# Two quantile searches: sixteen thresholds per round at their end, and a bracket from samples for the second

## The chip, the cores and the metric

The kernel runs on one core of a Trainium2 chip. Its engines are TensorE (PE; PEld is its weight load), VectorE (DVE), ScalarE (ACT), GpSimd (POOL) and SyncE (SP, which issues DMA here). Times are device microseconds (us) of the core; a profile is one execution, taken by the hardware profiler.

## The reference

A graph layer is followed by a feed-forward layer with quantised activations. Each activation matrix is scaled by its own 0.995 quantile, and that quantile is what the changed code looks for, once for the 10000 x 1024 inputs of the feed-forward layer and once for its 10000 x 64 hidden values:

```python
def _quant_act_int8(x):
    amax = jnp.maximum(jnp.quantile(jnp.abs(x), 1.0 - BOUNDARY_RANGE), EPS)
    s = QMAX / amax
    q = jnp.clip(jnp.round(x * s), QMIN, QMAX) / s
    return x + jax.lax.stop_gradient(q - x)
...
    h = _layernorm(x, ln_g, ln_b)
    h = _qlinear(h, w1)
    h = jax.nn.gelu(h, approximate=False)
    out = _qlinear(h, w2)
    return out
x = x + _L0_gnn_ref(_layernorm(x, axis=-1), edge_index, L0_gnn_W, L0_gnn_b)
x = x + _L0_ffn_ref(_layernorm(x, axis=-1)[None], L0_ffn_ln_g, L0_ffn_ln_b, L0_ffn_w1, L0_ffn_w2)[0]
```

`w1` (64 x 1024) and `w2` (1024 x 64) are made ternary (-1, 0, 1 times a scale) inside the kernel.

## The kernel before

The program is a chain of blocks; every engine waits at the end of a block until all have ended it.

1. The graph layer walks 79 tiles of 128 rows. It also keeps, for each tile and partition, the eight largest of the feed-forward inputs (`cand`, 128 x 632).
2. **First search** (block at L1252). `Search.round` halves an interval: DVE counts in each partition the candidates that reach a threshold (`trial`), PE adds the 128 counts with a matmul against ones (`sum_up`, L739), and DVE makes the next threshold in two small steps (L715, L719). Seven rounds count all 632 columns; then DVE takes the eight largest values below the interval's top in each partition (`near`), and twelve more rounds count only these eight. In the same block the ternary weights are made (POOL) and turned (PE), and SP issues 2 weight loads, 8 loads of feed-forward inputs (`h2_buf`) and, in `load_resident`, 28 loads of 0.5 MB that keep rows of `x1` in SBUF for the last stage.
3. A block that searches all values if a flag says that the candidates don't do (`full`, not entered here).
4. **Hidden stage** (79 tiles). DVE scales and rounds each tile (L1612, L1619), PE turns and multiplies it, ACT applies GELU into `G` (rows: 2 x 64 hidden units, columns: tokens), DVE takes the eight largest absolute values of every 64 tokens (L1628, L1629), and POOL copies these 16 values into `cand2` (L1533; 128 x 640). Ahead of the first tile DVE makes the scales `kap` and the sums of the ternary `w1` (`w1sum`, L1605, L1606). SP loads the tiles from 8 on as buffers come free.
5. **Second search** (block at L1655) over `cand2`: 31 halvings of the bit pattern of the value, 16 rounds over 640 columns (L1679), then 15 rounds over `near` (L1703). SP issues the last 12 loads of `load_resident`. Again a flag leads to a block that searches all of `G` (`fullg`, not entered here).
6. **Last stage.** DVE quantises `G`, PE multiplies by `w2`, DVE adds the rows of `x1` (L1888), ACT's queue stores the result; rows that are not kept in SBUF are loaded again.

`st.link(...)` marks a DVE instruction whose end the next DVE instruction waits for.

## Time and profile before

| | us |
|---|---|
| three timed runs | 1406.11, 1406.43 (median), 1406.82 |
| the profiled execution, its own time | 1408.08 |
| its span in the profile | 1406.3 |
| first search and what follows, to the hidden stage's first DVE step | 1041.6 to 1081.9 |
| hidden stage | 1081.9 to 1202.2 |
| second search, first DVE step to the quantile | 1202.2 to 1251.3 |
| last stage, from its first DVE step | 1253.3 to 1406.3 |

| engine | busy us (share of the span) |
|---|---|
| PE | 1132.1 (81%) |
| DVE | 1220.2 (87%) |
| ACT | 736.0 (52%) |
| POOL | 628.2 (45%) |

The shares are means over stages with different limits, so they say little about one stage; stretches of the span and the instructions in order of time say more. All stretches are counted from the start of the span.

### The profile page before, as it was taken

How to read it: one execution, taken by the hardware profiler on the slowest of the kernel's cores; microseconds unless marked ns; L12 is line 12 of the kernel's file. 1: busy time of each engine (PE TensorE's matmuls, PEld its weight loads, DVE VectorE, ACT ScalarE, POOL GpSimd, SP SyncE). 2: the span in 40 equal slices, each digit the busy share in tenths (PEclk: the TensorE clock that was granted, in tenths of full speed). 3: DMA queues.
4: the chain of work that ended last, by engine and by line, in shares of the span. 5: the costliest groups of instructions: out<-in, count | busy, mean ns of one | idle time of the engine just before them, and what ended most of it. 6: DMA issues, size and time to landing. Idle time of an engine off the chain costs nothing. (4 is left out here: it accounts for less than half of the span.)

```text
span 1406.3 us, 24143 instructions
## 1 busy us (share of the span) xinstructions
PE 1132.1 (81%) x6934; PEld 601.1 (43%) x6934; DVE 1220.2 (87%) x2644; ACT 736.0 (52%) x973; POOL 628.2 (45%) x393
## 2 busy tenths in 40 slices
PE   3599998999999999999999999999912888222322
PEld 3455554544444444444444454444411666110000
DVE  8778899898989899999999898989867999777887
ACT  7455555566566666565656666666621999100000
POOL 1245654656566565656565656656523223000000
PEclk8799999999999999999999999999955999655555
DMA  4345535545465555555554545454339998439999
GB/s 153 121 136 174 184 122 162 180 159 185 158 185 164 182 176 179 179 172 186 163 180 159 184 163 181 164 187 156 137 135 408 388 373 316 180 114 391 418 418 393
DMA packets 90377, 294.12 MB, mean 209 GB/s; under 512 B 13628, under 2 KB 13636, under 8 KB 90340
## 3 DMA queue, kind: packets, MB, share of 16 engines
q1 hardware_dynamic: 72036, 231.72, 47.7%
q10 hardware_dynamic: 11264, 40.97, 7.2%
q0 software_dynamic: 7040, 21.00, 5.1%
q8 instruction: 17, 0.28, 0.1%
q14 instruction: 20, 0.16, 0.0%
HBM read 149.74 MB, written 122.92 MB: 194 GB/s over the span
## 5 line engine op out<-in xcount | busy, mean ns | idle before, releaser
L909 PE MATMUL prod<-Whi,yhi 128*128 128x512 f16 x1264 | 377.3, 380 | 6.6 <-PEq L394 2.8
L909 PE MATMUL prod<-Wlo,yhi 128*128 128x512 f16 x1264 | 376.5, 380 | 0.0
L909 PE MATMUL prod<-Whi,ylo 128*128 128x512 f16 x1264 | 376.4, 379 | 0.0
L831 POOL TENSOR_TENSOR rows_b<-rows_b,lng 128x1024 f32<-128x1024 f32 x79 | 188.8, 2390 | 94.6 <-ACT rows_b L857 93.7
L303 POOL TENSOR_TENSOR rows_b<-rows_a,rows_b 128x1024 f16<-128x1024 f32 x40 | 85.3, 2132 | 255.8 <-ACT rows_b L291 249.1
L833 POOL TENSOR_TENSOR rows_b<-rows_b,lnb 128x1024 f32<-128x1024 f32 x79 | 188.7, 2388 | 6.2
L909 PEld LDWEIGHTS prod<-Wlo,yhi 128*128 128x128 f16 x1264 | 123.9, 98 | 150.1 <-issue 1.6
L909 PEld LDWEIGHTS prod<-Whi,ylo 128*128 128x128 f16 x1264 | 123.8, 98 | 149.6 <-issue 0.8
L909 PEld LDWEIGHTS prod<-Whi,yhi 128*128 128x128 f16 x1264 | 119.6, 98 | 144.6 <-issue 14.0
L951 DVE SCALAR_TENSOR_TENSOR mask<-rows_b,brk 128x1024 f32<-128x1024 f32 (+1 forms) x75 | 149.5, 1993 | 1.9 <-ACT rows_b L866 1.9
L281 ACT ACTIVATE rows_a<-rows_a,cf_x 128x1024 f32<-128x1024 f32 x79 | 97.9, 1240 | 89.3 <-DVE cf_x L242 89.3
L857 ACT ACTIVATE rows_b<-x,cf_e 128x1024 f32<-128x1024 f32 x79 | 98.1, 1242 | 66.2 <-DVE cf_e L983 66.2
L332 PE MATMUL zT<-ident,rows_a 128*128 128x128 f32 x632 | 119.4, 283 | 13.5 <-ACT rows_a L281 9.3
L1849 PE MATMUL o_po<-w2T,o_q 64*128 64x512 bf16 x158 | 45.1, 614 | 104.4 <-DVE o_q L1875 104.4
L968 DVE SCALAR_TENSOR_TENSOR x<-prod,dout,rows_a 128x1024 f32<-128x1024 f32 x79 | 101.1, 1280 | 19.9 <-PE prod L909 15.5
L333 PE MATMUL zT<-hit,rows_a 128*128 128x128 f16 x632 | 114.1, 221 | 0.0
L332 PEld LDWEIGHTS zT<-ident,rows_a 128*128 128x128 f32 x632 | 90.0, 142 | 41.0 <-issue 28.4
L953 DVE MAX8 top<-mask 128x8 f32<-128x1024 f32 (+1 forms) x79 | 97.0, 1228 | 7.1
L269 DVE TENSOR_TENSOR ylo<-zT,yhi 128x1024 f16<-128x1024 f32 x79 | 94.6, 1197 | 6.7 <-ACT yhi L297 6.7
L1585 ACT ACTIVATE x_resident<-h_pT,h_pos 128x1024 bf16<-128x1024 bf16 x79 | 85.8, 1107 | 16.8 <-PE h_pT L1543 15.4
L297 ACT ACTIVATE yhi<-zT 128x1024 f16<-128x1024 f32 x79 | 79.5, 1006 | 26.8 <-PE zT L333 26.8
L881 ACT ACTIVATE junk_layers<-rows_b,nhigh 128x1024 bf16<-128x1024 f32 (+1 forms) x75 | 86.2, 1149 | 12.7 <-DVEq L1007 3.9
(304 smaller groups left out, 1755.1 us busy)
## 6 DMA issues: line engine op xcount, KB each, us to landing
rows_a<-in_x SPq DMA_DIRECT2D x78, 512.0 KB, 4.5
x_rows<-x SPq DMA_DIRECT2D x78, 512.0 KB, 2.9
h_rows<-rows_b SPq DMA_DIRECT2D x78, 512.0 KB, 4.5
x_resident<-h_rows SPq DMA_DIRECT2D x78, 512.0 KB, 5.3
rows_a<-rows_b SPq DMA_DIRECT2D x160, 128.0 KB, 2.4
x_resident<-x_rows SPq DMA_DIRECT2D x40, 512.0 KB, 14.9
out_rows<-x_resident ACTq DMA_DIRECT2D x40, 512.0 KB, 5.7
o_x<-x_rows SPq DMA_DIRECT2D x38, 512.0 KB, 6.7
```

The lines of the kernel that those rows point to most:

```text
L269: nc.vector.tensor_tensor(ylo[:, t.odd, :], zT[t.odd][:, :], yhi[:, t.odd, :], ALU.subtract)\
L281: nc.scalar.activation(z32[:, t.odd, :], xs[:, t.slot, :], ACT.Identity, bias=cf["x"][:, t.slot, 1:2], scale=cf["x"][:, t.slot, 0:1]).then ...
L332: nc.tensor.matmul(o, z32[:, t.odd, dd], ident[:, :], start=True, stop=False, is_transpose=True)
L333: last = nc.tensor.matmul(o, zst[:, t.po, t.odd, dd], sel, start=False, stop=True)
L831: nc.gpsimd.tensor_tensor(hs[:, b.slot, :], hs[:, b.slot, :], lng[:, :], ALU.mult).then_inc(S["h1_ready"], 1)
L833: nc.gpsimd.tensor_tensor(hs[:, b.slot, :], hs[:, b.slot, :], lnb[:, :], ALU.add).then_inc(S["h2_ready"], 1)
L857: nc.scalar.activation(hs[:, b.slot, :], x1[:, b.odd, :], ACT.Identity, bias=cf["e"][:, b.slot, 1:2], scale=cf["e"][:, b.slot, 0:1]).then_ ...
L881: nc.scalar.activation(junk[0:rows, :], v[0:rows, :], ACT.Sign, bias=nhigh[0:rows, 0:1], accum_out=over[0:rows, bass.ds(t.t, 1)]).then_inc ...
L909: last = nc.tensor.matmul(prod[t.odd][:, hh], y[:, t.odd, dd], W[:, d, hh], start=(d == 0 and y is yhi and W is Whi), stop=(d == DC - 1 an ...
L951: st.link(v.scalar_tensor_tensor(out=mask[0:rows, :], in0=v_in[0:rows, :], scalar=brk[0:rows, 1:2], in1=v_in[0:rows, :], op0=ALU.is_le, op ...
L953: st.link(v.max(top8[0:rows, t.slot, :], mask[0:rows, :]))
L968: v.scalar_tensor_tensor(out=x1[:, b.odd, :], in0=prod[b.odd][:, :], scalar=dout[:, bass.ds(b.t, 1)], in1=xs[:, b.slot, :], op0=ALU.mult, ...
```

## The change

Both searches end differently. Instead of one threshold per round, a round `split` lays 16 thresholds (`ways`) over the interval that is left. DVE compares the eight values of `near` with all 16 in one instruction (128 x 128 results), adds them to 16 counts, PE sums the 16 columns over the partitions, and DVE counts how many of the 16 totals reach the rank and makes the next 16 thresholds. One such round stands for four halvings: the first search ends with 3 of them in place of 12 rounds, the second with 4 in place of 15.

The second search changes at its start too. POOL now writes `cand2` in another order (all largest values first, then all second ones). PE turns the five 128 x 128 chunks of `cand2` over the partitions into PSUM (`spread`), DVE takes the eight largest of five sets of 125 values in every partition, PE adds up the sets' eighth values, and their mean is the interval's lower edge (`low`). The values above it are turned into whole numbers (`whole`), and 5 rounds over 640 columns follow in place of 16. ACT counts the values above both edges; the flag of the full search now has four conditions.

The sums of the ternary `w1` move from the head of the hidden stage to the end of the first search's DVE program, as three adds. POOL makes the tables `ways_less` and `ways_unit` in the first block and an fp32 identity at the head of the hidden stage.

```diff
+        def first_ways(self, st, low, r):
+            st.link(nc.vector.tensor_scalar(self.ways[:, :], ways_less[:, r, :], low, float(WAYS ** (r + 1)), ALU.add, ALU.add))
+        def split(self, dve, st, total, n, r, aside=None):
+            v = nc.vector
+            shape = list(self.hits.shape)
+            st.link(v.tensor_tensor(self.hits[:, :, :], self.near[:, :].unsqueeze(1).broadcast_to(shape),
+                                    self.ways[:, :].unsqueeze(2).broadcast_to(shape), ALU.is_ge))
+            with nc.allow_low_precision(reason="sums of at most eight ones"):
+                v.tensor_reduce(self.many[:, :], self.hits[:, :, :], AX, ALU.add).then_inc(self.counted, 1)
+            if r:
+                st.link(v.tensor_scalar(self.pre[:, :], ways_less[:, r - 1, :], self.ways[:, 0:1], None, ALU.add))
+            if aside:
+                aside()
+            dve.wait_ge(self.summed, n + 1)
+            st.link(v.tensor_scalar(self.picked[:, :], total, self.k[:, 0:1], None, ALU.is_ge, ALU.add,
+                                    accum_out=self.passed[:, 0:1]))
+            if r:
+                st.link(v.scalar_tensor_tensor(out=self.ways[:, :], in0=ways_unit[:, r - 1, :], scalar=self.passed[:, 0:1],
+                                               in1=self.pre[:, :], op0=ALU.mult, op1=ALU.add))
+            else:
+                st.link(v.tensor_scalar(self.trial[:, 0:1], self.ways[:, 0:1], self.passed[:, 0:1], -1.0, ALU.add, ALU.add))
+        def sum_ways(self, pe, total, n):
+            pe.wait_ge(self.counted, n + 1)
+            nc.tensor.matmul(total, ones16[:, :], self.many[:, :], start=True, stop=True).then_inc(self.summed, 1)
...
-        WBITS, WIDE = 19, 7
+        WBITS, WIDE, SPLITS = 19, 7, 3
+        assert WIDE + 4 * SPLITS == WBITS
         find = Search(c, "range1", 1, top_bit=WBITS - 1, whole=True)
-        psum = ps(c, "range1_sums", [P, 8])
+        find.prepare(c, "range1", near)
...
+                for r in range(4):
+                    nc.gpsimd.iota(ways_less[:, r, :], [[WAYS ** r, WAYS]], base=-WAYS ** (r + 1), channel_multiplier=0,
+                                   allow_small_or_imprecise_dtypes=True).then_inc(s_pool, 1)
+                for r in range(3):
+                    nc.gpsimd.memset(ways_unit[:, r, :], float(WAYS ** (r + 1))).then_inc(s_pool, 1)
...
-                for n in range(WIDE, WBITS):
-                    find.round(dve, st, psum[:, 0:1], n, lambda cnt, thr: v.tensor_scalar(
-                        junk[:, 0:8], near[:, :], thr, None, ALU.is_ge, ALU.add, accum_out=cnt), aside=aside.get(n))
-                st.link(v.tensor_scalar(find.trial[:, :], find.trial[:, :], -0.5, 2.0 ** -23, ALU.add, ALU.mult))
+                dve.wait_ge(s_pool, 9)
+                find.first_ways(st, edge[:, 0:1], SPLITS - 1)
+                for n in range(SPLITS):
+                    find.split(dve, st, psum[:, 0:WAYS], WIDE + n, SPLITS - 1 - n, aside=aside.get(WIDE + n))
+                st.link(v.tensor_scalar(find.trial[:, :], find.trial[:, :], 2.0 ** -23, None, ALU.mult))
                 st.link(v.scalar_tensor_tensor(out=amax[:, 0:1], in0=find.trial[:, :], scalar=step[:, 0:1], in1=brk[:, 0:1],
                                                op0=ALU.mult, op1=ALU.add))
+                dve.wait_ge(s_tc, 1)
+                st.link(v.tensor_tensor(w1half[:, :, :], w1T[:, 0:4, :], w1T[:, 4:8, :], ALU.add))
+                st.link(v.tensor_tensor(w1half[:, 0:2, :], w1half[:, 0:2, :], w1half[:, 2:4, :], ALU.add))
+                st.link(v.tensor_tensor(w1sum[:, :], w1half[:, 0, :], w1half[:, 1, :], ALU.add))
...
+                    nc.gpsimd.memset(identf[:, :], 0.0).then_inc(s_id, 1)
+                    pool.wait_ge(s_id, 7)
+                    nc.gpsimd.affine_select(out=identf[:, :], in_=identf[:, :], compare_op=ALU.not_equal, fill=1.0, base=0,
+                                            pattern=[[-1, P]], channel_multiplier=1).then_inc(s_id, 1)
...
-                        rows, n = (H, 8) if t.last else (P, 16)
+                        rows, n = (H, 1) if t.last else (P, 2)
                         wait_alone(pool, s_top, t.half + 1)
-                        nc.gpsimd.tensor_copy(cand2[0:rows, bass.ds(t.half * 16, n)], top16[0:rows, t.po, 0:n]).then_inc(s_c, 1)
+                        nc.gpsimd.tensor_copy(by_order[0:rows, bass.ds(t.half * 2, n), :],
+                                              top16[0:rows, t.po, 0:8 * n].rearrange("p (a k) -> p a k", k=8)).then_inc(s_c, 1)
...
-                    st.link(v.tensor_tensor(kap[:, 1:2], kap[:, 3:4], gam[:, 0:1], ALU.mult))
-                    st.link(v.tensor_reduce(w1sumf[:, :], w1T[:, :, :].rearrange("p k h -> p h k"), AX, ALU.add))
-                    v.tensor_copy(w1sum[:, :], w1sumf[:, :]).then_inc(s_kap, 1)
+                    v.tensor_tensor(kap[:, 1:2], kap[:, 3:4], gam[:, 0:1], ALU.mult).then_inc(s_kap, 1)
...
+            BITS2, WIDE2, SPLITS2 = 21, 5, 4
+            assert WIDE2 + 4 * SPLITS2 == BITS2
+            find = Search(c, "range2", 1, top_bit=BITS2 - 1, whole=True)
...
+                @block.scalar
+                def _(act):
+                    act.wait_ge(s_parts, 2)
+                    nc.scalar.activation(signs[:, :], whole[:, :], ACT.Sign, accum_out=held[:, 0:1]).then_inc(s_held, 1)
+                    act.wait_ge(s_held, 1)
+                    nc.scalar.activation(signs[:, :], whole[:, :], ACT.Sign, bias=far[:, 0:1], accum_out=held[:, 1:2]).then_inc(s_held, 1)
...
+                    for k in range(ALL // P):
+                        last = nc.tensor.matmul(spread[:, k * P:(k + 1) * P], cand2[:, k * P:(k + 1) * P], identf[:, :],
+                                                start=True, stop=True, is_transpose=True)
+                    last.then_inc(s_pe, 1)
+                    pe.wait_ge(s_parts, 1)
+                    nc.tensor.matmul(pmean[:, :], ones[:, :], sam[:, :], start=True, stop=True).then_inc(s_pe, 1)
...
+                    by_chunk = spread[:, :].rearrange("p (k u) -> p k u", u=P)
+                    for n in range(SETS):
+                        last = v.max(sam[:, n * 8:n * 8 + 8], by_chunk[:, :, n * SET:(n + 1) * SET])
+                    last.then_inc(s_parts, 1)
+                    dve.wait_ge(s_pe, 2)
+                    st.link(v.tensor_reduce(low[:, 1:2], pmean[:, :].rearrange("p (a k) -> p k a", k=8)[:, 7, :], AX, ALU.add))
+                    st.link(v.tensor_scalar(low[:, 0:1], low[:, 1:2], 1.0 / (SETS * P), None, ALU.mult))
+                    st.link(v.tensor_scalar(step[:, 0:1].bitcast(I32), low[:, 0:1].bitcast(I32), 0x7F800000, None, ALU.bitwise_and))
+                    st.link(v.tensor_scalar(step[:, 0:1], step[:, 0:1], 2.0 ** -60, None, ALU.max))
+                    st.link(v.reciprocal(step[:, 1:2], step[:, 0:1]))
+                    st.link(v.tensor_scalar(step[:, 1:2], step[:, 1:2], 2.0 ** 23, None, ALU.mult))
+                    v.tensor_scalar(whole[:, :], spread[:, :], low[:, 0:1], step[:, 1:2], ALU.subtract, ALU.mult).then_inc(s_parts, 1)
...
+                    for n in range(WIDE2):
                         find.round(dve, st, psum[:, 0:1], n, lambda cnt, thr: v.tensor_scalar(
+                            junk[:, :], whole[:, :], thr, None, ALU.is_ge, ALU.add, accum_out=cnt), first=(n == 0), aside=aside.get(n))
...
-                    for n in range(ROUNDS - LEFT, ROUNDS):
-                        find.round(dve, st, psum[:, 0:1], n, lambda cnt, thr: v.tensor_scalar(
-                            junk[:, 0:8], near[:, :], thr, None, ALU.is_ge, ALU.add, accum_out=cnt),
-                            aside=lost_some if n == ROUNDS - LEFT + 2 else None)
-                    st.link(v.tensor_copy(amax[:, 1:2], find.trial[:, 0:1].bitcast(F32)))
...
+                    st.link(v.scalar_tensor_tensor(out=edge[:, 2:3], in0=edge[:, 0:1], scalar=step[:, 2:3], in1=low[:, 0:1],
+                                                   op0=ALU.mult, op1=ALU.add))
+                    dve.wait_ge(s_parts, 3)
+                    v.tensor_scalar(junk[:, 0:2 * PAIRS], cand2[:, 7 * 2 * PAIRS:ALL], edge[:, 2:3],
+                                    None, ALU.is_ge, ALU.add, accum_out=above[:, 1:2]).then_inc(s_parts, 1)
...
+                    held_totals()
+                    find.first_ways(st, edge[:, 0:1], SPLITS2 - 1)
+                    for n in range(SPLITS2):
+                        find.split(dve, st, psum[:, :], WIDE2 + n, SPLITS2 - 1 - n, aside=aside.get(WIDE2 + n))
+                    st.link(v.scalar_tensor_tensor(out=amax[:, 1:2], in0=find.trial[:, :], scalar=step[:, 2:3], in1=low[:, 0:1],
+                                                   op0=ALU.mult, op1=ALU.add))```

The first place is DVE at the end of the second search. Before, one round over `near` is four rows, and 15 such rounds stand there one after the other (the `flags` row stands in the third alone):

```order
L1703 TENSOR_SCALAR r2_masked,range2_count<-range2_near,range2_trial 128x8
L710 TENSOR_SCALAR range2_bit<-range2_bit 128x2
L1700 TENSOR_SCALAR flags<-range2_lost_sums 128x1
L715 SCALAR_TENSOR_TENSOR range2_less<-range2_sums,range2_rank,range2_bit 128x1
L719 SCALAR_TENSOR_TENSOR range2_trial<-range2_trial,range2_less,range2_bit 128x1
```

After the change a round is six rows (with one of the rows on `range2_chk`), and four such rounds stand there, the last of them without the row on `range2_ways_less`:

```order
L742 TENSOR_TENSOR range2_hits<-range2_near,range2_ways 128x128
L745 TENSOR_REDUCE range2_counts<-range2_hits 128x16
L747 TENSOR_SCALAR range2_ways_less<-ways_less,range2_ways 128x16
L1795 TENSOR_SCALAR range2_chk<-range2_totals 128x1
L751 TENSOR_SCALAR range2_picked,range2_passed<-range2_sums,range2_rank 128x16
L754 SCALAR_TENSOR_TENSOR range2_ways<-ways_unit,range2_passed,range2_ways_less 128x16
```

PE's sum lies between the second row and the fifth, as it lay between the first row and the row on `range2_less` before.

The second place is the start of the second search on DVE, after the change. Before, the rounds over 640 columns began right behind four memsets; now these rows stand ahead of them:

```order
L1771 MAX r2_sample<-range2_spread 128x8 x5
L1774 TENSOR_REDUCE range2_low<-range2_sample_sums 128x1
L1775 TENSOR_SCALAR range2_low<-range2_low 128x1
L1776 TENSOR_SCALAR range2_step<-range2_low 128x1
L1777 TENSOR_SCALAR range2_step<-range2_step 128x1
L1778 RECIPROCAL range2_step<-range2_step 128x1
L1779 TENSOR_SCALAR range2_step<-range2_step 128x1
L1780 TENSOR_SCALAR r2_whole<-range2_spread,range2_low,range2_step 128x640
L1800 TENSOR_SCALAR r2_hits,range2_count<-r2_whole,range2_trial 128x640
```

All but the last are new; PE's five turns stand ahead of the first and its sum of the samples between the first and the second.

The third place is DVE at the head of the hidden stage, before:

```order
L1604 TENSOR_TENSOR kap<-kap,gam 128x1
L1605 TENSOR_REDUCE h_w1sumf<-w1T 128x64
L1606 CAST h_w1sum<-h_w1sumf 128x64
L1612 TENSOR_SCALAR x1_resident<-x1_resident,kap 128x1024 x2
L1619 TENSOR_SCALAR x1_resident<-x1_resident 128x1024
```

and the end of the first search on DVE, after the change, where three rows do what the second and the third row above did:

```order
L1445 SCALAR_TENSOR_TENSOR amax<-range1_trial,range1_step,brk 128x1
L1448 TENSOR_TENSOR ffn_w1_sums<-w1T 128x256
L1449 TENSOR_TENSOR ffn_w1_sums<-ffn_w1_sums 128x128
L1450 TENSOR_TENSOR w1_sums<-ffn_w1_sums 128x64
```

The sums of `w1` so moved across the end of a block.

## Rows read from the trace of the kernel before

**Rows 1.** Stretches (start:end): busy us of each engine, granted PE clock, DMA share, GB/s

```profile
1060.00:1075.00 15.00, 4.42 (x32) 3.19 (x32) 11.45 (x67) 1.62 (x2) 6.36 (x5) 0.50 1.03 409
...
1115.00:1130.00 15.00, 13.35 (x187) 10.57 (x185) 15.00 (x34) 14.36 (x22) 3.87 (x6) 1.00 0.99 374
...
1202.00:1215.00 13.00, 1.29 (x7) 0.72 (x7) 10.29 (x39) 0.00 (x0) 0.00 (x0) 0.58 0.92 355
...
1300.00:1350.00 50.00, 14.92 (x52) 3.17 (x52) 42.55 (x70) 0.00 (x0) 0.00 (x0) 0.50 1.03 419
```

**Rows 2.** SP's issues in order of time: start us, us, what, count

```profile
1048.16 31.78 SPq L1214 DMA_DIRECT2D x_resident<-x_rows  x28
...
1202.13 6.25 SPq L1214 DMA_DIRECT2D x_resident<-x_rows  x12
```

**Rows 3.** DVE in order of time, first search's end to the hidden stage

```profile
1061.86 0.22 DVE L1388 TENSOR_SCALAR_CACHE_REDUCE junk_range<-range_near,range_trial 128x8 f32<-128x8 f32 x1
...
1075.69 0.22 DVE L1392 SCALAR_TENSOR_TENSOR amax<-range_trial,range_step,brk 128x1 f32<-128x1 f32 x1
1081.92 0.15 DVE L1600 TENSOR_SCALAR kap<-amax 128x1 f32<-128x1 f32 x1 [6.01 <-PEq L1405]
...
1082.89 1.01 DVE L1605 TENSOR_REDUCE h_w1sumf<-w1T 128x64 f32<-128x512 bf16 x1
...
1084.05 1.41 DVE L1612 TENSOR_SCALAR x_resident<-x_resident,kap 128x1024 f32<-128x1024 f32 x2
```

**Rows 4.** DVE in order of time, second search

```profile
1202.21 0.06 DVE L693 MEMSET range_trial<- 128x1 int32 x1 [0.63 <-PEq L1485]
...
1202.50 0.88 DVE L1679 TENSOR_SCALAR_CACHE_REDUCE r_masked<-cand,range_trial 128x640 bf16<-128x640 f32 x1
...
1230.57 0.15 DVE L1682 TENSOR_SCALAR range_edge<-range_trial 128x1 int32<-128x1 int32 x1
...
1234.24 0.22 DVE L1703 TENSOR_SCALAR_CACHE_REDUCE r_masked<-range_near,range_trial 128x8 bf16<-128x8 f32 x1
...
1246.75 0.22 DVE L1703 TENSOR_SCALAR_CACHE_REDUCE r_masked<-range_near,range_trial 128x8 bf16<-128x8 f32 x1
...
1247.33 0.22 DVE L715 SCALAR_TENSOR_TENSOR range_less<-range_sums,range_rank,range_bit 128x1 int32<-128x1 f32 x1 [0.27 <-PE range_sums L739]
...
1247.84 0.22 DVE L1703 TENSOR_SCALAR_CACHE_REDUCE r_masked<-range_near,range_trial 128x8 bf16<-128x8 f32 x1
...
1251.11 0.15 DVE L1706 COPY amax<-range_trial 128x1 f32<-128x1 f32 x1
1253.32 0.15 DVE L1860 TENSOR_SCALAR kap<-amax 128x1 f32<-128x1 f32 x1 [2.06 <-PEq L1717]
```

**Rows 5.** The page's costliest groups: count, busy us, mean ns, idle before

```profile
L332 PE MATMUL zT<-ident,rows_a 128*128 128x128 f32 x632 | 119.4, 283 | 13.5 <-ACT rows_a L281 9.3
...
L968 DVE SCALAR_TENSOR_TENSOR x<-prod,dout,rows_a 128x1024 f32<-128x1024 f32 x79 | 101.1, 1280 | 19.9 <-PE prod L909 15.5
```

**Rows 6.** DVE in order of time, three single instructions

```profile
1043.50 0.61 DVE L1338 TENSOR_SCALAR range_whole<-cand,brk,range_step 128x632 f32<-128x632 f32 x1
...
1060.69 0.82 DVE L1383 MAX8 range_near<-junk_range 128x8 f32<-128x632 f32 x1
...
1094.82 0.23 DVE L1628 MAX8 h_top<-h_abs 128x8 f32<-128x64 f32 x1 [2.43 <-ACT h_abs L1579]
```

**Rows 7.** ACT and PE in order of time, one instruction each from the first search

```profile
1041.65 0.82 ACT L1264 ACTIVATE x_resident<-cand,nlow 128x632 f32<-128x632 f32 x1 [5.90 <-PEq L1053]
...
1059.80 0.59 PE L1307 MATMUL range_above_sums<-range_above,ones 128*128 128x1 f32 x2 [1.81 <-DVE junk_range L1378]
```

**Rows 8.** POOL in order of time: head and end of the hidden stage

```profile
1083.13 0.29 POOL L1526 TENSOR_SCALAR_AFFINE_SELECT h_ident<-h_ident 128x128 bf16<-128x128 bf16 x1 [0.15 <-POOL h_pos L1524]
...
1194.14 1.11 POOL L1533 COPY cand<-h_top 128x16 f32 x1 [1.68 <-DVE h_top L1629]
...
1199.46 0.20 POOL L1533 COPY cand<-h_top 128x16 f32<-128x16 f32 x1 [2.09 <-DVE h_top L1629]
```

More of the change, by code:

```diff
@@ L1210, in build @@
     s_res = sem(first, "x1_resident_loaded")
+    WAYS = 16
+    w1sum = sb(first, "w1_sums", [P, H], BF16)
+    ways_less, ways_unit = sb(first, "ways_less", [P, 4, WAYS]), sb(first, "ways_unit", [P, 3, WAYS])
     def load_resident(sp, lo, hi):
@@ L1298, in _ @@
                 nc.tensor.matmul(psum[:, 0:2], ones[:, :], part[:, :], start=True, stop=True).then_inc(s_tot, 1)
-                for n in range(WBITS):
+                for n in range(WIDE + SPLITS):
                     if n == 3:
@@ L1305, in _ @@
                     if n == WIDE:
[L1306 to L1310 removed]
+                        pe.wait_ge(s_part, 3)
+                        nc.tensor.matmul(pab[:, 0:1], ones[:, :], above[:, 0:1], start=True, stop=True).then_inc(s_tot, 1)
+                        pe.wait_ge(s_part, 4)
+                        nc.tensor.matmul(plost[:, 0:1], ones[:, :], above[:, 1:2], start=True, stop=True).then_inc(s_tot, 1)
+                    if n == WIDE + 1:
                         pe.wait_ge(s_pool, 2)
[L1312 removed]
+                        pe.wait_ge(s_tq, 1)
                         for k in range(DC):
@@ L1675, in _ @@
                     st = Steps(dve, s_dve)
+                    v.memset(far[:, :], 0.5 - float(1 << BITS2))
+                    v.memset(find.k[:, :], float(RANK2))
                     find.start(st)
-                    st.link(v.memset(find.k[:, :], float(RANK2)))
-                    for n in range(ROUNDS - LEFT):
-                        find.round(dve, st, psum[:, 0:1], n, lambda cnt, thr: v.tensor_scalar(
-                            junk[:, :], cand2[:, :], thr, None, ALU.is_ge, ALU.add, accum_out=cnt), first=(n == 0))
@@ L1688, in _ @@
-                    v.tensor_scalar(junk[:, 0:2 * PAIRS], cand2[:, :].rearrange("p (t k) -> p t k", k=8)[:, :, 7], low,
-                                    None, ALU.is_ge, ALU.add, accum_out=above[:, 1:2]).then_inc(s_above, 1)
-                    dve.wait_ge(s_above, 2)
-                    st.link(v.scalar_tensor_tensor(out=masked[:, :], in0=cand2[:, :], scalar=high, in1=cand2[:, :],
-                                                   op0=ALU.is_le, op1=ALU.mult))
+                    dve.wait_ge(s_pe, 1)
@@ new lines, in _ @@
+                    for n in range(WIDE2):
+                        find.round(dve, st, psum[:, 0:1], n, lambda cnt, thr: v.tensor_scalar(
+                            junk[:, :], whole[:, :], thr, None, ALU.is_ge, ALU.add, accum_out=cnt), first=(n == 0), aside=aside.get(n))
+                    v.tensor_tensor(edge[:, 0:1], find.trial[:, :], find.bit[:, 1:2], ALU.subtract)
+                    st.link(v.tensor_tensor(edge[:, 1:2], find.trial[:, :], find.bit[:, 1:2], ALU.add))
+                    v.tensor_scalar(junk[:, :], whole[:, :], edge[:, 1:2], None, ALU.is_ge, ALU.add, accum_out=above[:, 0:1])\
+                        .then_inc(s_parts, 1)
@@ new lines, in _ @@
+                    st.link(v.scalar_tensor_tensor(out=edge[:, 2:3], in0=edge[:, 0:1], scalar=step[:, 2:3], in1=low[:, 0:1],
[3 more added lines that the diff above has]
+                                    None, ALU.is_ge, ALU.add, accum_out=above[:, 1:2]).then_inc(s_parts, 1)
+                    st.link(v.scalar_tensor_tensor(out=masked[:, :], in0=whole[:, :], scalar=edge[:, 1:2], in1=whole[:, :],
+                                                   op0=ALU.is_lt, op1=ALU.mult))
@@ L1693, in _ @@
                     st.link(v.max(near[:, :], masked[:, :]))
-                    v.tensor_scalar(above[:, 2:3], near[:, 7:8], low, None, ALU.is_ge).then_inc(s_above, 1)
-                    dve.wait_ge(s_aboves, 1)
+                    dve.wait_ge(s_parts, 4)
+                    v.tensor_scalar(above[:, 2:3], near[:, 7:8], edge[:, 0:1], None, ALU.is_ge).then_inc(s_parts, 1)
+                    dve.wait_ge(s_pe, 4)
                     st.link(v.tensor_tensor(find.k[:, :], find.k[:, :], pab[:, 0:1], ALU.subtract))
-                    def lost_some():
-                        dve.wait_ge(s_aboves, 2)
-                        st.link(v.tensor_scalar(flags[:, 2:3], plost[:, 0:1], 0.0, None, ALU.is_gt))
```

120 lines of the change are left out of this document (75 added, 45 removed).

## The prediction

> **What bounds the kernel now.** The page's shares are no help: DVE is busy for most of the span, but the change touches two short stretches in which one engine waits for another, instruction by instruction. I first read the stretches of the span [rows 1]. Beside the first search the DMA engines are full (share 1.03, 409 GB/s). In the hidden stage DVE has no idle time (15.00 of 15.00), so the stage starts and ends as DVE does. In the second search DMA falls away (355 GB/s over the first 13 us) and no engine is full: its time is a chain. The last stage is a DMA stage (419 GB/s) and only waits to begin.
>
> Next I read what ends each search. The second one is DVE's chain: first row at 1202.21, quantile at 1251.11 + 0.15 = 1251.26, next stage at 1253.32 [rows 4]. The block ends cost 2.06 us behind DVE's last step. The first one looks alike: DVE's quantile is there at 1075.69 + 0.22 = 1075.91. But the next stage starts at 1081.92 [rows 3], six us later, not two. SP's queue tells why: its 28 issues run from 1048.16 for 31.78 us, to 1079.94 [rows 2], and 1079.94 + 1.98 = 1081.92. So the first block ends when SP has issued its last load, 4 us after DVE, and the searches differ: DVE's time counts in the second and is covered in the first.
>
> **First search: worth nothing by itself.** Its narrow rounds run from 1061.86 to 1075.69 [rows 3], 13.8 us. Three split rounds at 1.6 us (worked out below), 0.2 for the first thresholds, about 0.2 for the end and some 0.8 for the three adds of `w1` (256, 128 and 64 columns) make 6.0, so DVE would be done near 1068.1, and the cover is SP until 1079.94: 11.8 us of it. If DVE ended the block and not SP, the gain would be 1075.9 - 1068.1 = 7.8 us. POOL's tables and PE's turns of the weights between the split rounds must fit into the same 11.8 us. I book 0.
>
> This rests on SP taking 1.135 us per issue (31.78 / 28), while the 12 of the second search take 0.52 each (6.25 / 12) [rows 2]; beside a full DMA SP is held back to the pace of the transfers. The Trainium skill ("DMA: Bandwidth & Descriptors", Issuing engines are not separate DMA queues) says that the time a sequencer takes to initiate a DMA "is usually small relative to the DMA itself"; by that rule SP would be done early, DVE would end the block and the 7.8 us would come through. The trace disagrees with its 31.78 us.
>
> **Hidden stage: 0.4 us.** The sums of `w1` leave its head. DVE's five steps on `kap` take 1081.92 to 1082.89, then the sums, then the first tile at 1084.05 [rows 3]. Without them DVE stands at 1082.89, but it also waits for POOL's constants, whose last one ends at 1083.13 + 0.29 = 1083.42 [rows 8]. So at most 0.6 us come out. POOL then makes the fp32 identity beside DVE's first steps, which may take some of it back: 0 to 0.6, and I take 0.4. The stage is DVE's, so the rest of it shifts along.
>
> POOL's copy writes 16 values with gaps in place of 16 in a row. It takes 0.20 us when DVE is idle and 1.11 beside it [rows 8]; there are 39 of them in 1084.05 to 1202.21, one per 3.0 us, so 1.9 us of slack hide it. I book 0.
>
> **Second search, start.** Five terms take the place of nothing.
> - PE's five fp32 turns: 283 ns each by the like ones of the graph layer [rows 5], 1.4, and 0.1 for the first load. The granted clock averages 0.58 from 1202 to 1215 [rows 1]; between its levels 1.0 and 0.5 (2.4 and 1.2 GHz) that leaves 0.08 / 0.5 x 13 = 2.1 us at the upper one, so the turns still fall there. 1.5; bounds 1.2 and, all at the lower level, 2.9.
> - Five eights-of-125: 0.23 us for 64 columns and 0.82 for 632 [rows 6] are 1.04 ns per column, so 0.29 each, 1.45 in a row. They don't wait for each other, which shortens that; reading PSUM lengthens it. 1.3 (1.0 to 1.8).
> - Sum of the samples: two fp32 passes on PE 0.59 [rows 7], and the way there and back. In a narrow round DVE's count (0.22) and the step behind the sum start 1247.33 - 1246.75 = 0.58 apart [rows 4], so way and one short matmul are 0.36. With 0.59 in place of the short matmul, and 40 columns: 0.85 (0.77 to 1.1).
> - Six small linked steps at (1082.89 - 1081.92) / 5 = 0.19 [rows 3]: 1.15.
> - `whole`: 0.61 us from SBUF [rows 6], 1.28 x 640 / 1024 = 0.80 at the rate of a step that reads PSUM [rows 5]. It reads PSUM: 0.8 (0.65 to 0.85).
>
> Together 5.6 (4.7 to 7.8).
>
> **Second search, middle.** The 16 rounds over 640 columns ran from 1202.50 to 1230.57 [rows 4], 1.754 each; five make 8.8, where sixteen made 28.1. Their counts are of the same kind and size. ACT's two counts, about 1 us each by its like [rows 7], hide behind four of these rounds (7.0 us) before PE waits for them. From there to the first narrow round were 1234.24 - 1230.57 = 3.67; the change adds one small step for the edge's value, the sums of ACT's counts and the first thresholds, 0.2 each: 4.3 (4.1 to 4.5).
>
> **Second search, end.** A narrow round is 1247.84 - 1246.75 = 1.09, and 15 of them with one wait at the start run from 1234.24 to 1251.11, 16.9 us [rows 4]. No row shows a split round. Its parts: the 128 comparisons 0.23 + 64 x 0.00104 = 0.30 and 0.03 for the link; the 16 counts 0.30 by the same rate, 0.37 if the sum of `w1` is the like (1.01 us for 512 columns [rows 3], 1.7 ns per column behind a fixed 0.15); way and matmul 0.36, with two small steps in between that may take 0.40; the test of 16 totals 0.29; the next thresholds 0.25. That is 0.33 + 0.33 + 0.40 + 0.29 + 0.25 = 1.6 (1.4 to 2.0), and four are 6.4 (5.6 to 8.0). I take the middle since each part lies next to a row of its kind. The last step is 0.25.
>
> **Sum.** 5.6 + 8.8 + 4.3 + 6.4 + 0.25 = 25.35 in place of 49.05 (1202.21 to 1251.26): 23.7 us saved, 19.6 with all upper bounds, 25.6 with all lower ones. The 12 loads of `x1` don't become the next cover: SP is done at 1208.4 [rows 2], 4.6 of their 6.3 MB move by 1215 at 355 GB/s [rows 1], and the rest at 409 GB/s takes 4 us, to about 1219; the last stage would begin near 1229. That stage moves the same bytes and shifts whole. With the hidden stage's 0.4 the gain is 24.1 (19.6 to 26.2). The profiled span goes from 1406.3 to 1382.2 and its execution from 1408.08 to 1384.0; the median of the runs, 1.65 lower than that execution, from 1406.43 to 1382.3. The case's own range is 1380.2 to 1386.8.
>
> **Rivals.** (a) The first search's gain comes through after all, because not SP but something behind DVE ends that block: 1382.3 - 7.8 = 1374.5. Against it stand SP's 1079.94, which fits the next stage's start as well as 1251.26 fits the other's, and a DMA that is full; for it, that SP needed only 0.52 us per issue elsewhere. (b) A new wait inside the second search (turns at the lower clock, PE late with the sums of lost values, ACT late): 3 to 8 us more, 1387 to 1390. (c) Slower: POOL's copy with gaps. Above 3.0 us it would set the pace of the hidden stage through DVE's wait for it; at 3.6 us 39 pairs eat the 24 us, at 4.0 the time is 1382.3 + 39 = 1421. Against it: the same 16 values take 0.20 us alone. (d) The change doesn't do what it says: the bracket misses, the flag is set, and all of `G` is searched, 31 rounds of ten passes over 1024 columns at about 1.28 us [rows 5], 397 us: 1780. Worked out from the reference's inputs, the mean of the samples is 1.734, the bracket ends at 1.984, and the quantile is 1.805; 4143 candidates lie above the lower edge and 1645 above the upper, with the wanted one the 3201st; in the final window a partition holds at most 4 of the 8 it may. So it is unlikely.
>
> **How the numbers follow.** Forecast 0.82; (a) 0.06; (b) 0.05; (c) 0.02; (d) 0.02; a gain just above the bounds 0.03. The range reaches a little beyond the case's own on both sides for the runs' scatter and (b)'s near end: 1379.5 to 1387.5. A measurement can tell about 0.2%, 2.8 us. Forecast, (a), (b) and the last are all faster by more: 0.95, with 0.01 taken off for no change; same 0.02, slower 0.03.
>
> **What would show it.** In the profile after: SP's last issue of the first block still near 1079.9, with DVE done some 10 us before; the hidden stage's first tile about 0.4 us sooner; the second search about 25 us long, with 1.75 us per wide round and 1.6 per split round; no rows of the full search. A first block that ends with DVE, split rounds of 2 us or more, or idle time of DVE for POOL's copy would make the prediction wrong.

## The result, and the profile after

The changed kernel takes 1381.36 us (median of 4 runs, 1381.14 to 1384.67) where the kernel before took 1406.44 (1406.11 to 1406.82): a ratio of 0.9824 [0.9812, 0.9837]. The forecast was 1382.3 in a range of 1379.5 to 1387.5. The profiled execution spans 1379.4 us, 26.9 less than before.

The first search's block, in order of time: start us, us, engine, line, and in brackets how long the engine had been idle and for whom. They answer to [rows 2, 3].

```profile
1048.10 30.98 SPq L1255 DMA_DIRECT2D x_resident<-x_rows  x28
```

```profile
1064.68 0.73 DVE L742 TENSOR_TENSOR range_hits<-range_near,range_ways 128x128 f16<-128x128 f32 x1
...
1069.19 0.19 DVE L1450 TENSOR_TENSOR w_sums<-ffn_w_sums 128x64 bf16<-128x64 bf16 x1
1080.99 0.15 DVE L1662 TENSOR_SCALAR kap<-amax 128x1 f32<-128x1 f32 x1 [11.60 <-PEq L1462]
...
1082.74 1.45 DVE L1672 TENSOR_SCALAR x_resident<-x_resident,kap 128x1024 f32<-128x1024 f32 x2 [0.82 <-POOL h_ident L1583]
...
1095.89 0.75 DVE L1672 TENSOR_SCALAR x_resident<-x_resident,kap 128x1024 f32<-128x1024 f32 x1 [0.59 <-DMA x_resident<-h_rows]
```

DVE is done at 1069.38, where it was done at 1075.91 before. Then it is idle for 11.60 us, and `kap` comes 1.91 us behind SP's last issue (1048.10 + 30.98 = 1079.08). The 0.9 us by which `kap` is earlier than before is SP's: its 28 issues took 30.98 us and not 31.78. That is scatter: they took 30.2 to 31.8 in the profiles here with 28 loads. The bracket puts the end of the wait down to PE's sequencer, which only meets the others at the block's end; that SP was the late one is read from its issue time. The last row is a wait that the rows of before don't have at this place: a tile of `h_rows` that hadn't come.

It is the issuing that the block waits for, and not the data. The page's row for these loads (count, KB each, median us from issue to landing) says that they land much later than `kap` comes; for the last three of the block the median is 15.4.

```profile
x_resident<-x_rows SPq DMA_DIRECT2D x40, 512.0 KB, 14.9
```

The second search on DVE, which answers to [rows 4]:

```profile
1201.98 0.06 DVE L1765 MEMSET range_far<- 128x1 f32 x1 [0.64 <-PEq L1542]
...
1202.80 1.07 DVE L1771 MAX8 r_sample<-range_spread 128x8 f32<-128x125 f32 x5 [0.64 <-PE range_spread L1741]
1204.61 0.16 DVE L1774 TENSOR_REDUCE range_low<-range_sample_sums 128x1 f32<-128x5 f32 x1 [0.74 <-PE range_sample_sums L1745]
...
1205.75 0.94 DVE L1780 TENSOR_SCALAR r_whole<-range_spread,range_low,range_step 128x640 f32<-128x640 f32 x1
1206.73 0.88 DVE L1800 TENSOR_SCALAR_CACHE_REDUCE r_hits<-r_whole,range_trial 128x640 bf16<-128x640 f32 x1
...
1215.40 0.16 DVE L1803 TENSOR_TENSOR range_edge<-range_trial,range_bit 128x1 f32<-128x1 f32 x1
...
1219.49 0.29 DVE L742 TENSOR_TENSOR range_hits<-range_near,range_ways 128x128 f16<-128x128 f32 x1
1219.82 0.28 DVE L745 TENSOR_REDUCE range_counts<-range_hits 128x16 f16<-128x128 f16 x1
1220.02 0.22 DVE L747 TENSOR_SCALAR range_ways_less<-ways_less,range_ways 128x16 f32<-128x16 f32 x1
1220.28 0.15 DVE L1794 TENSOR_SCALAR range_chk<-range_totals 128x1 f32<-128x1 f32 x1
1220.48 0.23 DVE L751 TENSOR_SCALAR_CACHE_REDUCE range_picked<-range_sums,range_rank 128x16 f32<-128x16 f32 x1
...
1220.76 0.23 DVE L754 SCALAR_TENSOR_TENSOR range_ways<-ways_unit,range_passed,range_ways_less 128x16 f32<-128x16 f32 x1
1221.03 0.29 DVE L742 TENSOR_TENSOR range_hits<-range_near,range_ways 128x128 f16<-128x128 f32 x1
...
1225.63 0.22 DVE L1823 SCALAR_TENSOR_TENSOR amax<-range_trial,range_step,range_low 128x1 f32<-128x1 f32 x1
1227.96 0.15 DVE L1978 TENSOR_SCALAR kap<-amax 128x1 f32<-128x1 f32 x1 [2.11 <-PEq L1835]
```

The quantile is there at 1225.63 + 0.22 = 1225.85, 23.87 us behind the first row (49.05 before). One whole split round stands there, 1219.49 to 1221.03, 1.54 us; the next stage again begins 2.11 us behind DVE. What the turns and ACT's counts did:

```profile
1201.94 0.74 PE L1741 MATMUL range_spread<-range_ident,cand 128*128 128x128 f32 x5 [1.49 <-PEq L1542]
```

```profile
1206.73 0.74 ACT L1734 ACTIVATE r_signs<-r_whole 128x640 bf16<-128x640 f32 x1 [5.66 <-DVE r_whole L1780]
...
1208.33 0.19 ACT L1736 ACTIVATION_READ_ACCUMULATOR r_signs<-r_whole,range_far 128x1 f32 x1
```

The five turns together took 0.74 us here, where the granted clock was 1.00 (the upper level, 2.4 GHz). ACT was done at 1208.5, long before its totals were wanted.

The stretches, as in [rows 1]: start and end; busy us of PE, PEld, DVE, ACT, POOL; granted PE clock, DMA share, GB/s.

```profile
1060.00:1075.00 15.00, 3.14 (x23) 2.43 (x23) 8.30 (x31) 1.62 (x2) 5.03 (x4) 0.50 1.03 409
1115.00:1130.00 15.00, 13.33 (x187) 10.59 (x186) 15.00 (x35) 14.34 (x22) 3.76 (x6) 1.00 0.97 358
1202.00:1215.00 13.00, 2.68 (x14) 1.89 (x14) 10.04 (x42) 1.75 (x4) 0.00 (x0) 0.56 0.95 366
1215.00:1227.00 12.00, 2.38 (x10) 1.84 (x10) 9.55 (x43) 0.00 (x0) 0.00 (x0) 0.50 0.33 130
1300.00:1350.00 50.00, 14.83 (x52) 3.12 (x52) 41.17 (x67) 0.00 (x0) 0.00 (x0) 0.50 1.03 417
```

The first search's block has the same full DMA with less DVE under it, and the hidden stage is still DVE's. In the second search the loads are through near 1219, 17 us in: a DMA share of 0.95, then of 0.33. The last stage is again full.

Five marks of each trace say where the span went (SP's first issue of `x_rows`; first tile of the hidden stage; first DVE row of the second search; `kap` of the last stage; end). Those between the marks, for before and after: 35.9 and 34.6; 118.2 and 119.2; 51.1 and 26.0; 153.0 and 151.4. So 25.1 us of the 26.9 come from the second search, 1.3 from ahead of the hidden stage; 1.1 of these are lost inside it; and 1.5 are the last stage's. The last difference is scatter: the last stage took 151.4 to 153.8 us in the profiles of the kernels here that load 28 rows first and leave that stage alone. The medians are 25.1 us apart too; that this is the second search's part to a tenth is chance, since the other parts move by more than that from one execution to the next.

### The profile page after: what moved, and what is told of

Read it like the earlier page. It is cut to its first block and busy times, and to the rows that moved or that the text cites. A ratio compares the mean times of both kernels' runs of the same rounds, so it can differ in the third digit from the quotient of the medians.

```text
span 1379.4 us, 23962 instructions
## 1 busy us (share of the span) xinstructions
PE 1129.6 (82%) x6912; PEld 599.5 (43%) x6912; DVE 1197.9 (87%) x2517; ACT 737.9 (53%) x977; POOL 631.3 (46%) x402
## 5 line engine op out<-in xcount | busy, mean ns | idle before, releaser
L281 ACT ACTIVATE rows_a<-rows_a,cf_x 128x1024 f32<-128x1024 f32 x79 | 97.9, 1240 | 89.3 <-DVE cf_x L242 89.3
L332 PE MATMUL zT<-ident,rows_a 128*128 128x128 f32 x632 | 118.4, 281 | 13.2 <-ACT rows_a L281 8.3
L1006 DVE SCALAR_TENSOR_TENSOR x<-prod,dout,rows_a 128x1024 f32<-128x1024 f32 x79 | 101.1, 1280 | 19.9 <-PE prod L947 15.6
L332 PEld LDWEIGHTS zT<-ident,rows_a 128*128 128x128 f32 x632 | 89.3, 141 | 40.8 <-issue 28.9
## 6 DMA issues: line engine op xcount, KB each, us to landing
rows_a<-in_x SPq DMA_DIRECT2D x78, 512.0 KB, 4.5
x_rows<-x SPq DMA_DIRECT2D x78, 512.0 KB, 2.9
h_rows<-rows_b SPq DMA_DIRECT2D x78, 512.0 KB, 4.9
x_resident<-h_rows SPq DMA_DIRECT2D x78, 512.0 KB, 5.3
x_resident<-x_rows SPq DMA_DIRECT2D x40, 512.0 KB, 14.9
out_rows<-x_resident ACTq DMA_DIRECT2D x40, 512.0 KB, 5.5
o_x<-x_rows SPq DMA_DIRECT2D x38, 512.0 KB, 6.7
```

Of the source, the lines that this page charges most:

```text
L281: nc.scalar.activation(z32[:, t.odd, :], xs[:, t.slot, :], ACT.Identity, bias=cf["x"][:, t.slot, 1:2], scale=cf["x"][:, t.slot, 0:1]).then ...
L332: nc.tensor.matmul(o, z32[:, t.odd, dd], ident[:, :], start=True, stop=False, is_transpose=True)
L1006: v.scalar_tensor_tensor(out=x1[:, b.odd, :], in0=prod[b.odd][:, :], scalar=dout[:, bass.ds(b.t, 1)], in1=xs[:, b.slot, :], op0=ALU.mult, ...
```

## The experiments

The theory: the first search's gain is covered by SP's issue of 28 loads, and the whole gain is DVE's chain in the second search. Each run was compared with the kernel before on its own chip (1407.36, 1407.28 and 1407.7 us there), so ratios are compared; the changed kernel's is 0.9824 [0.9812, 0.9837].

**The changed kernel with the first search's end as before**

```diff
...
+                for n in range(WIDE, WBITS):
+                    find.round(dve, st, psum[:, 0:1], n, lambda cnt, thr: v.tensor_scalar(
+                        junk[:, 0:8], near[:, :], thr, None, ALU.is_ge, ALU.add, accum_out=cnt), aside=aside.get(n))
...
-                find.first_ways(st, edge[:, 0:1], SPLITS - 1)
-                for n in range(SPLITS):
-                    find.split(dve, st, psum[:, 0:WAYS], WIDE + n, SPLITS - 1 - n, aside=aside.get(WIDE + n))
...
```

(PE's sums follow: one `sum_up` per round.)

> The changed kernel with the first search's end as before: 12 halvings over the eight values in place of 3 split rounds; all else (second search, sums of w1 at the end of the first search) stays changed. Theory (SP's issue of the 28 loads ends the first block, the split rounds there are covered): the same as the changed kernel, 1381.4 us within 1; DVE done near 1077, the next stage still near 1081. Rival (the first search's 7 us are part of the gain): 1381.4 + 6.5 = 1388.

1383.2 us (1382.48 to 1384.93), ratio 0.9832 [0.9819, 0.9846]. The intervals overlap, and the rival's 1388 us (a ratio of 0.987) is outside. SP issued from 1050.11 for 31.50 us in its trace, to 1081.61, and the first search ended here:

```profile
1079.44 0.19 DVE L1447 TENSOR_TENSOR w_sums<-ffn_w_sums 128x64 bf16<-128x64 bf16 x1
1083.56 0.15 DVE L1659 TENSOR_SCALAR kap<-amax 128x1 f32<-128x1 f32 x1 [3.93 <-PEq L1459]
```

Counted from SP's first issue DVE is 8.2 us later than in the changed kernel (29.5 against 21.3), and `kap` only 0.6. It still comes 1.95 behind SP. With the halvings the cover was thin, though: 2.0 us.

**The kernel before with the first search's part alone** (its second search, and POOL's copy for it, as before)

> The kernel before with the first search's part of the change alone (3 split rounds, sums of w1 moved, tables and fp32 identity on POOL); the order of cand2 and the second search as before. Theory: as before, 1406.2 us, between 1405.4 and 1406.8: the block waits for SP, and what the hidden stage's head loses is given back where it waits for its loads. Rival (first search counts): 1406.4 - 6.5 = 1400.

1408.26 us (1405.61 to 1409.61), ratio 1.0005 [0.9996, 1.0014]: no gain, and rival (a) of the prediction falls. DVE is done 11 us before the next stage:

```profile
1069.32 0.19 DVE L1450 TENSOR_TENSOR w_sums<-ffn_w_sums 128x64 bf16<-128x64 bf16 x1
1080.41 0.15 DVE L1661 TENSOR_SCALAR kap<-amax 128x1 f32<-128x1 f32 x1 [10.90 <-PEq L1462]
```

**20 loads in the first block instead of 28, in the changed kernel and in the kernel before** (the other 20 are issued in the second search's block, where 12 were)

```diff
-    RES, EARLY = 40, 28
+    RES, EARLY = 40, 20
```

> The changed kernel with 20 loads of x1 in the first block and 20 in the second search's, in place of 28 and 12. Theory: SP then ends its first issues 8 x 1.28 = 10.2 us sooner, near 1068.9, and DVE ends the first block near 1069.4, so the next stage starts near 1071.3, 9.7 us sooner; the second search is 23.9 us long and its 20 loads take 25.6 us from its start, which covers them but for a us at most: 1371.7 us, between 1371 and 1374. Rival 1 (not SP ends the first block): 1381.4. Rival 2 (the 20 loads become the second block's end): 1381.4 - 9.7 + 4 or more, 1376 and up.

> The kernel before with the same 20 and 20 loads. Theory: DVE's own end of the first search, 1075.9, ends the block in place of SP's 1079.9, so 4.0 us less: 1402.4 us; with the run above this gives the split rounds of the first search 5 to 6 us once they are not covered. Rival (something else holds the block until 1081.9): 1406.4.

The changed kernel: 1374.95 us (1373.61 to 1376.16), ratio 0.9771 [0.9757, 0.9784]. The kernel before: 1403.2 (1401.16 to 1406.25), ratio 0.9976 [0.9966, 0.9985]. So eight issues fewer give 0.0024 (3.4 us) in the kernel before, where DVE with its halvings then ends the block (`kap` at 1078.14, 2.08 behind the quantile, SP done at 1069.71), and 0.0053 (7.5 us) where DVE is done near 1070. By these ratios the first search's part is worth some 4 us with eight issues fewer (give or take 3, by the intervals); 5 to 6 were expected. From SP's first issue to the hidden stage's first tile it was 25.8 us in the changed kernel and 31.3 in the kernel before, so at its own place the part is worth 5.5, 0.4 of it the hidden stage's head; some of it is lost again in the last stage. In the changed kernel's run SP's line reads:

```profile
1049.81 22.30 SPq L1255 DMA_DIRECT2D x_resident<-x_rows  x20
...
1193.12 14.69 SPq L1255 DMA_DIRECT2D x_resident<-x_rows  x20
```

`kap` stands at 1073.86, 1.75 behind SP's end (1072.11) again, not behind DVE's as was expected: the 20 issues took 22.30 us in this run. (In the second run of the same kernel, further down, they took 20.18 and DVE ended the block.) From SP's first issue to the second search it was 143.4 us instead of 153.9, 10.5 less. But the last stage took 153.9 and began with a wait, which the changed kernel with 28 loads and the kernel before don't have:

```profile
1219.34 0.15 DVE L1978 TENSOR_SCALAR kap<-amax 128x1 f32<-128x1 f32 x1 [2.10 <-PEq L1835]
...
1222.39 0.28 DVE L1989 TENSOR_SCALAR o_qf<-G,kap 128x128 f32<-128x128 f32 x1 [1.27 <-DMA x_resident<-x_rows]
1223.11 2.47 DVE L2006 SCALAR_TENSOR_TENSOR x_resident<-o_po,kap,x_resident 128x1024 f32<-128x1024 f32 x2
```

The last loads of `x1` are late now: 20 of them fill the 26 us of the second search (351 and 408 GB/s in its halves), and the search has become too short to hide them. The forecast allowed a us for this, and 0.9 us is what the last stage's first result came late (3.77 us behind `kap`, 2.90 in the changed kernel). The time still missed the forecast's 1371 to 1374, by 1 us, and stayed below the rival's 1376; the last stage is 2.4 us longer than the changed kernel's in its profile, and beyond the 0.9 that may be scatter.

**The second search with halvings instead of splits** (turns and bracket stay)

```diff
...
-                    find.first_ways(st, edge[:, 0:1], SPLITS2 - 1)
-                    for n in range(SPLITS2):
-                        find.split(dve, st, psum[:, :], WIDE2 + n, SPLITS2 - 1 - n, aside=aside.get(WIDE2 + n))
+                    for n in range(WIDE2, BITS2):
+                        find.round(dve, st, psum[:, 0:1], n, lambda cnt, thr: v.tensor_scalar(
+                            junk[:, 0:8], near[:, :], thr, None, ALU.is_ge, ALU.add, accum_out=cnt), aside=aside.get(n))
...
```

> The changed kernel with the second search's last 16 bits found by 16 halvings (the round of the kernel before) in place of four splits; turn and bracket stay. Theory: nothing covers the end of the second search (SP's 12 loads are issued by 1208), so the whole difference shows: 16 halvings at 1.09 us and about 0.25 us of start against the 6.14 us that the four splits took, 11.5 us more than the changed kernel, so about 1392.9 us, ratio to before about 0.9905. Rival, the end of this search is covered by loads as that of the first one is: about 1381.4 us, ratio 0.982.

1394.26 us (1391.48 to 1395.58), ratio 0.9904 [0.9888, 0.9921], forecast 0.9905. From the second search's first row to `kap` of the last stage it took 37.4 us instead of 26.0: 11.4 more. So the splits give about 11.4 of the 25.1 us, and turns and bracket, which save wide rounds, the other 13.7 (by subtraction; no run leaves them out). One of its halvings and its end:

```profile
1234.08 0.22 DVE L1818 TENSOR_SCALAR_CACHE_REDUCE r_hits<-range_near,range_trial 128x8 bf16<-128x8 f32 x1
...
1235.17 0.22 DVE L1818 TENSOR_SCALAR_CACHE_REDUCE r_hits<-range_near,range_trial 128x8 bf16<-128x8 f32 x1
...
1236.44 0.22 DVE L1821 SCALAR_TENSOR_TENSOR amax<-range_trial,range_step,range_low 128x1 f32<-128x1 f32 x1
```

A halving is 1.09 us for one bit, as before; a split 1.54 for four.

**Nine wide rounds and three splits**

```diff
-            BITS2, WIDE2, SPLITS2 = 21, 5, 4
+            BITS2, WIDE2, SPLITS2 = 21, 9, 3
...
```

> The changed kernel with 9 wide rounds and 3 splits in the second search (5 and 4): four wide rounds of 1.73 us in place of one split of 1.54 us. Theory: 5.4 us more than the changed kernel, about 1386.8 us, ratio about 0.9862. Rival, a round of whole passes and a split of 16 cost alike by the step, so that only the number of steps counts: three steps more, 4.6 us, 1386 us; not to be told from it by the time alone, but by the trace (length of a round). Rival, the wide rounds are hidden behind loads: 1381.4 us.

1388.47 us (1387.74 to 1390.11), ratio 0.9869 [0.9853, 0.9886], forecast 0.9862. The stretch from the first row to `kap` grew by 5.5 us (forecast 5.4). Its nine wide rounds run from 1205.85 to 1221.51, 1.74 each, its splits are 1.54 apart:

```profile
1205.85 0.88 DVE L1799 TENSOR_SCALAR_CACHE_REDUCE r_hits<-r_whole,range_trial 128x640 bf16<-128x640 f32 x1
...
1221.51 0.16 DVE L1802 TENSOR_TENSOR range_edge<-range_trial,range_bit 128x1 f32<-128x1 f32 x1
...
1225.61 0.29 DVE L742 TENSOR_TENSOR range_hits<-range_near,range_ways 128x128 f16<-128x128 f32 x1
...
1227.15 0.29 DVE L742 TENSOR_TENSOR range_hits<-range_near,range_ways 128x128 f16<-128x128 f32 x1
```

Each round has its own price, and the sum of the prices is the time: nothing covers this chain. The rival that only the number of steps counts would give 4.6, which the time alone can't tell from 5.4; the trace's 1.74 and 1.54 refute it.

**The changed kernel again**

> The changed kernel as it is, on the chip of these runs, as their measure: 1381.4 us, ratio 0.9824, by every theory.

1383.46 us (1379.05 to 1387.04), ratio 0.982 [0.9802, 0.9839]. Its profile is of the slowest of these executions, and it shows what varies: the second search to `kap` took 26.6 us and not 26.0. The five turns took 1.30 us here, each 422 ns and not 273, and DVE waited for them:

```profile
1204.08 1.30 PE L1741 MATMUL range_spread<-range_ident,cand 128*128 128x128 f32 x5 [1.49 <-PEq L1542]
```

```profile
1205.49 1.07 DVE L1771 MAX8 r_sample<-range_spread 128x8 f32<-128x125 f32 x5 [1.21 <-PE range_spread L1741]
```

The granted clock was 0.50 over these turns, the lower level (1.2 GHz), and 1.00 over those of the profile further up. PE had stood idle for 1.49 us ahead of them in both.

**Loads in three places: 18 in the first block, 8 behind the hidden stage's last load, 14 in the second search**

```diff
-    RES, EARLY = 40, 28
+    RES, EARLY, LATE = 40, 18, 8
...
                     tiles_over(sp, load)
+                    load_resident(sp, RES - LATE, RES)
...
-                    load_resident(sp, EARLY, RES)
+                    load_resident(sp, EARLY, RES - LATE)
```

> The changed kernel with 18 loads of resident rows in the first search's block (28 before), 8 behind the last load of the hidden stage, and 14 in the second search's block. Theory: the first block then ends with DVE (1069.4), not with SP's issue, so the hidden stage starts 9 us sooner and loses its waits for loads (1.5 us, as with 20 loads first); the second block has 14 loads of 1.25 us, 17.5 us of its 24, so the last stage gives nothing back: about 1370.5 us, ratio about 0.9740. Rival, the last stage is a matter of the bytes left to move and gives back 2.4 us however the loads are spread, as with 20 loads first: about 1373 us, ratio about 0.9757. Rival, the 8 loads delay the last tiles of the hidden stage: 1374 us or more.

1371.64 us (1369.82 to 1372.89), ratio 0.975 [0.9733, 0.9766], forecast 0.9740. DVE ends the first block now: SP's 18 issues end at 1065.80, DVE later.

```profile
1069.04 0.19 DVE L1450 TENSOR_TENSOR w_sums<-ffn_w_sums 128x64 bf16<-128x64 bf16 x1
1071.24 0.15 DVE L1663 TENSOR_SCALAR kap<-amax 128x1 f32<-128x1 f32 x1 [2.01 <-PEq L1462]
...
1190.54 0.06 DVE L1766 MEMSET range_far<- 128x1 f32 x1 [0.64 <-PEq L1542]
...
1217.09 0.15 DVE L1979 TENSOR_SCALAR kap<-amax 128x1 f32<-128x1 f32 x1 [2.10 <-PEq L1836]
1220.00 2.48 DVE L2007 SCALAR_TENSOR_TENSOR x_resident<-o_po,kap,x_resident 128x1024 f32<-128x1024 f32 x2 [0.20 <-PE o_po L1968]
```

The last stage's first result comes 2.91 us behind `kap`, as in the changed kernel (1230.86 - 1227.96 = 2.90); with 20 loads first it came 3.77 behind. It takes 151.0 us in all. Whether this arrangement beats 20 loads first by more than that 0.9 was asked of both on one chip:

> The kernel with 20 loads first, beside the one with its loads in three places, on one chip. If the last stage starts late because 20 loads fill the whole of the second search's block: 2 to 3 us above the kernel with its loads in three places. If the two differ only by the start of the hidden stage (0.4 us in their traces) and by the scatter of the last stage (151.0 to 153.9 us in the ten traces so far): within 1 us of it.

> The kernel with 18 loads in the first block, 8 behind the hidden stage's last load and 14 in the second search's block. First theory (a full second block delays the last stage): ratio about 0.9745 against 0.9765 of the kernel with 20 loads first. Second theory (scatter): the two ratios within 0.0007 of each other.

20 loads first: 1374.67 us (1370.11 to 1375.78), ratio 0.9753 [0.9736, 0.977], last stage 154.3 us, with a wait for `x_rows` of 1.25 us at the same place. Here SP was done at 1068.72, and the block ended 2.02 us behind DVE:

```profile
1048.54 20.18 SPq L1255 DMA_DIRECT2D x_resident<-x_rows  x20
```

```profile
1071.79 0.15 DVE L1662 TENSOR_SCALAR kap<-amax 128x1 f32<-128x1 f32 x1 [2.02 <-PEq L1462]
```

Three places: 1371.3 (1371.04 to 1373.39), ratio 0.9743 [0.973, 0.9757], last stage 151.3 us. The medians are 3.4 us apart and were 3.3 apart in the runs before, on two chips, and the traces agree twice on the last stage. But the runs with 20 loads reach down to 1370.11, the intervals overlap, and the ratios differ by 0.001, between the two forecasts. 0.9 us of delay is shown; the rest of the 3 us stays open. Either version is clearly below both kernels (0.975 and 0.974, against 1 and 0.982); the one with loads in three places has the lowest median, but not by more than the noise.

## Why the prediction was right, step by step

**What ends the first block.** Right, and shown: SP's last issue, in every trace with 28 loads. One issue, 1.11 us, is short beside the 15 us until its load lands; it is 28 of them in a row that hold the block. DVE was done at 1069.38 where 1068.1 was worked out. Two of its steps took 0.63 and 0.73 us where their likes in the second search take 0.23 and 0.29. The cover of 11.8 us was 9.7 long (1069.38 to 1079.08). The term of 0 held (ratio 1.0005). What it was said to be worth without SP was too high: 7.8 us, where DVE was done 6.5 sooner than before and, with 20 loads, 5.5 us show at the hidden stage's first tile and some 4 in the time. With 20 loads the block of the changed kernel ended with SP in one trace and with DVE in the other; with 18 it ended with DVE in both.

**Hidden stage, 0.4.** The head is right: it lost 0.38 us, as worked out, from `kap` to the first tile (2.13 before, 1.75 after), and POOL's constant is the wait that was named (0.82). That the rest of the stage only shifts along is not right: from the first tile to the second search it took 119.2 us in the changed kernel where it took 118.2 before.

Pairs of its first tiles, by the MAX8 that ends each, are 3.48, 2.80 and 3.72 us apart, and 2.78 later on; the kernel before had 2.79, 2.84 and 3.68. So the first pair is what is new, with the wait for `h_rows` of 0.59; in two other traces with 28 loads that wait was 0.88 and 1.43, and the stage took 120.0 and 119.7. The runs with halvings in the second search and with nine wide rounds have the same head; there the stage took 117.5 us with no such wait, and the first pairs took 2.8. With 20 or 18 loads first no wait for `h_rows` is left in the changed kernel's stage either, and it took 117.5 or 117.6.

The third pair is another matter than the loads: it took 3.72 us in the kernel before with 20 loads too, where no row waits for `h_rows`. It goes with the granted clock: 0.68 from 1096 to 1101 here, 0.72 before, 0.53 to 0.61 from 1094 to 1098 in the kernel before with 20 loads, and 1.00 at this place in the run with halvings in the second search, whose pairs take 2.8. Which of the two makes the other is not shown. And the changed kernel with the first search's end as before took 119.4 us with neither, with 3.1 us at every fourth pair from the sixth on; this cause stays open. In all, the stage took 117.5 to 120.0 us in the traces, and a few tenths at the head can't be told from that.

POOL's copy with gaps cost nothing: a median of 0.88 us instead of 0.64, and no idle time of DVE for it but 0.3 us at the last one, as before. Rival (c) falls.

**Second search, 25.35.** Measured 23.87, so 25.2 us saved where 23.7 was the sum and 25.6 its upper bound. By terms:

- Start: 4.75 where 5.6 stood, just above the lower bound of 4.7. The turns took 0.74 instead of 1.5, under their lower bound of 1.2. Each shows 273 ns, as the graph layer's 283 [rows 5] said; but they overlap, the last starts 0.5 us behind the first, and the step that failed is that five such times were added up. Even at the lower clock level they took 1.30 together, where 2.9 was the bound. The five eights took 1.07 instead of 1.3, and `whole` 0.94 instead of 0.8, over its bound of 0.85.
- Five wide rounds: 8.67 where 8.8 stood; middle: 4.09 where 4.3 did.
- Four splits: 6.14, 1.54 each, where 6.4 stood. From the counts' start to the test of the totals it is 0.66 (1219.82 to 1220.48), where 0.33 and 0.40 stood.
- Last step: 0.22.

All terms but `whole` came out below their values, the start by most, 1.5 us together; the runs' scatter of some 3 us is larger. So the mechanism is shown, and that the median came within 1 us of the forecast is in part luck: in the profile, 1.5 us more than the sum from the second search, 0.9 from SP's issues and 1.5 from the last stage stand against 1.1 lost in the hidden stage, and the medians moved by 25.1 us where the spans moved by 26.9.

**The next cover.** Right: with 12 loads the second search stays a chain, as the runs with halvings and with nine wide rounds show to within 0.1 us in their traces. With 20 loads its limit is reached. Rivals (b) and (d) fall: no wait in the search is longer than 0.74 us, and no row of a full search appears. Of (b) a small part did come in three other traces, the turns at the lower clock, but it costs 0.57 us (26.55 to `kap` where it took 25.98) and not 3 to 8.

## What to carry to other kernels

Before a chain is shortened, ask in each place where it stands what ends the block: split rounds were worth 11 us in one block and nothing in the other, and the row that told this was a queue's issue time, added to its start. A cover by another engine can be moved: the 8 to 10 loads that held the first block up had room in later stages, which gave another 7 to 10 us. A shorter chain hides less, so loads moved under it must be counted against its new length.
